# Four graph layers on 64 graphs: layer 0 normalised from a transposed input, layer 3's softmax on broadcast rows, a new order of the engines' work

## The diff under test

The host also gives the input transposed (`xT_in`, features on the partitions). For pairs 2 to 31, negative mean and reciprocal deviation of each node are written to a scratch tensor in HBM and read back onto all 128 partitions as rows (`m0_rows`); GpSimd adds and multiplies `xT0` with them, and the result takes the place of the transposed tile in PSUM. Layer 3's scores are turned by broadcast transposes, so that every partition has the row; the maximum and the sum are taken on all partitions, the exponential of the column is taken by itself, and the second transpose is gone. The row sums of alpha come from a scalar_tensor_tensor with the small constant added afterwards. PSUM banks are dealt out anew, some tiles share places, and each engine has one order for steps 10 to 27 and lists of their own for the steps before and behind them.

```diff
...
-STAGES = 9
+STEADY_FROM, STEADY_TO = 10, 28
+TURNS_BY_DMA = 2
...
+        xT0 = sb("xT0", 2, C, G, N)
+        norm_parts0 = sb("norm_parts0", 2, G, 2)
+        negmean0, rstd0 = norm_parts0[:, :, :, 0], norm_parts0[:, :, :, 1]
...
+        m0_rows = sb("m0_rows", 2, N * G * 2)
...
+        m0_scratch = nc.dram_tensor("m0_scratch", (2, N * G * 2), F32, kind="Internal").ap()
...
-        w3row = psum[0:G, 1, 0:N]
-        w3col = psum[:, 3, 0:G]
...
+        w3row = psum[:, 2, 0:G * N]
...
+        def turned0(p, s):
+
+            return turn0 if p < TURNS_BY_DMA else normed0T[:, s].rearrange("p c j n -> p c (j n)")
+
+        def row0(s, v):
+
+            return (m0_rows[:, s].rearrange("p (n j v) -> p v j n", j=G, v=2)[:, v]
+                    .unsqueeze(1).broadcast_to([P, C, G, N]))
...
+                last = sync.dma_start(xT0[:, s], xT_in[p])
+                last.then_inc(s_load_xT[s], 16)
...
+                sync.wait_ge(s_negmean0, p + 1)
+                last = sync.dma_start(m0_scratch[s].rearrange("(n j v) -> n j v", j=G, v=2), norm_parts0[:, s])
+                last.then_inc(s_m0_put[s], 16)
+
+            def do_m0_get(p):
+                s = p % 2
+                sync.wait_ge(s_m0_put[s], landed(p - 2))
+                last = sync.dma_start(m0_rows[:, s], m0_scratch[s].partition_broadcast(P))
+                last.then_inc(s_m0_get[s], 16)
...
+            for k in range(STEADY_FROM, STEADY_TO):
+                do_load_x(k)
+                do_m0_put(k - 1)
+                do_load_xT(k - 1)
+                do_m0_get(k - 1)
+                do_load_adjT0(k - 1)
+                do_load_adjT2(k - 5)
+                do_store(k - 9)
+                do_load_adj1(k - 3)
...
-                    last = pool.tensor_scalar(normed0[:, s, 0], x0[:, s, 0], negmean0[:, s, 0:1], rstd0[:, s, 0:1],
-                                              ALU.add, ALU.mult)
...
+            def do_centred0(p):
+                s = p % 2
+                pool.wait_ge(s_load_xT[s], landed(p - 2))
+                pool.wait_ge(s_m0_get[s], landed(p - 2))
+                last = pool.tensor_tensor(xT0[:, s], xT0[:, s], row0(s, 0), ALU.add)
+                last.then_inc(s_centred0, 1)
+
+            def do_normed0T(p):
+                s = p % 2
+                pool.wait_ge(s_centred0, p - 1)
+                last = pool.tensor_tensor(normed0T[:, s], xT0[:, s], row0(s, 1), ALU.mult)
+                last.then_inc(s_normed0T, 1)
...
+                last = act.activation(h_hi0[:, s], turned0(p, s), ACT.Relu)
+                last.then_inc(s_hi0, 1)
...
+                for j in range(G):
+                    last = act.activation(exp3[:, s, j], row[:, j], ACT.Exp, bias=negmax3[:, s, j:j + 1], accum_out=sum3[:, s, j:j + 1])
...
+                    last = act.activation(expcol3[:, s, j:j + 1], w3[:, s, j:j + 1], ACT.Exp, bias=negmax3[:, s, j:j + 1])
...
-                    last = pe.transpose(w3row, w3[:, s], ident[:, :])
...
+                    last = pe.transpose(w3row[:, N * j:N * (j + 1)], w3[:, s, j:j + 1].broadcast_to([N, P]), ident[:, :])
...
-                    last = pe.transpose(w3col, soft3[:, s], ident[0:G, 0:G])
...
+            for k in range(STEADY_FROM, STEADY_TO):
+                do_v2_hi(k - 7)
+                do_v2_lo(k - 7)
+                do_w3row(k - 8, s_h0, k - 2)
+                do_hop10_lo(k - 5)
+                do_keyq_hi(k - 3)
+                do_keyq_lo(k - 3)
+                do_val0_hi(k - 3, s_exp3, k - 7)
+                do_transT(k - 5)
+                do_val0_lo(k - 3)
+                do_wh1row(k - 6, s_keyq_out, k - 2)
+                do_turn1_0(k - 4, s_elu_pos, k - 6)
+                do_turn1_1(k - 4)
+                do_hop1_t(k - 5)
+                do_score0(k - 3)
+                do_hop2_hi(k - 4)
+                do_hop0_t(k - 5)
+                do_turn3_0(k - 7)
+                do_turn3_1(k - 7)
+                do_hop2_lo(k - 4)
+                do_mix0(k - 3)
+                do_vqk_hi(k - 7, s_x2, k - 4)
+                do_vqk_lo(k - 7)
+                do_sjrow(k - 4)
+                do_mixh(k - 6)
+                do_adjk(k - 7, s_x1, k - 2)
+                do_hop10_hi(k - 4)
...
-                        last = vec.tensor_tensor_reduce(alpha[:, s, j], exp1[:, s, j], adj1[:, s, j], 1.0, ROWSUM_EPS, ALU.mult, ALU.add,
-                                                        accum_out=rowsum1[:, s, j:j + 1])
...
+                    last = vec.scalar_tensor_tensor(alpha[:, s, j], exp1[:, s, j], 1.0, adj1[:, s, j], ALU.mult, ALU.mult,
+                                                    accum_out=rowsum1[:, s, j:j + 1])
...
+                last = vec.tensor_tensor(w3col_sb[:, s], expcol3[:, s], suminv3[:, s], ALU.mult)
+                last.then_inc(s_soft3, 1)
...
```

More of the change, by code:

```diff
@@ L28, with landed @@
 S_COLS = 1031
[L31 to L62, removed]
+def landed(p):
+    return 16 * (p // 2) + 16
 def accumulate(pe, out, terms, start=False, stop=False):
@@ new lines, in _ @@
+            do_rstd0(0)
+            do_norm0_1(0)
+            do_norm0_0(0)
+            do_rstd0(1)
+            do_norm0_0(1)
+            do_norm0_1(1)
+            do_xb(0)
+            do_xb(1)
+            do_att0(0)
+            do_rstd0(2)
+            do_xb(2)
+            do_rstd1(0)
+            do_norm1_1(0)
+            do_norm1_0(0)
+            do_rstd0(3)
+            do_centred0(2)
+            do_att0(1)
+            do_normed0T(2)
+            do_xb(3)
+            do_rstd0(4)
@@ L490, in _ @@
+            do_rstd2(31)
+            do_out(28)
+            do_out(29)
+            do_rstd3(30)
+            do_norm3_0(30)
+            do_norm3_1(30)
+            do_rstd3(31)
+            do_norm3_1(31)
+            do_norm3_0(31)
+            do_out(30)
+            do_out(31)
         @block.scalar
@@ new lines, in do_h0, with do_keyq_out @@
+            def do_h0(p):
+                s = p % 2
+                act.wait_ge(s_lo0, p + 1)
+                last = act.activation(h0[:, s], turned0(p, s), ACT.Relu)
+                last.then_inc(s_h0, 1)
+            def do_keyq_out(p):
+                s = p % 2
+                if p == 0:
+                    act.wait_ge(s_vectors, 1)
+                act.wait_ge(s_keyq_lo, p + 1)
+                for m in range(C):
+                    last = act.activation(keyq_sb[:, s, m, :], keyq[:, m, :], ACT.Identity, bias=vectors[:, m:m + 1])
+                last.then_inc(s_keyq_out, 1)
@@ new lines, in do_leaky1, with do_exp1 @@
+            def do_leaky1(p):
+                s = p % 2
+                act.wait_ge(s_sjrow, p + 1)
+                row = by_graph(sjrow)
+                for j in range(G):
+                    last = act.activation(leaky1[:, s, j], row[:, j], ACT.Prelu, bias=hop2_cols[:, s, 0, j:j + 1], alpha=SLOPE)
+                last.then_inc(s_leaky1, 1)
+            def do_exp1(p):
+                s = p % 2
+                act.wait_ge(s_leaky1, p + 1)
+                last = act.activation(exp1[:, s], leaky1[:, s], ACT.Exp)
+                last.then_inc(s_exp1, 1)
@@ new lines, in do_trans, with do_transT_up @@
+            def do_trans(p):
+                s = p % 2
+                act.wait_ge(s_rowinv1, p + 1)
+                for j in range(G):
+                    last = act.activation(trans[:, s, j], alpha[:, s, j], ACT.Identity, scale=rowinv1[:, s, j:j + 1])
+                last.then_inc(s_trans, 1)
+            def do_transT_up(p):
+                s = p % 2
+                act.wait_ge(s_transT, p + 1)
+                last = act.activation(transT_upper[:, s], transT, ACT.Copy)
+                last.then_inc(s_transT_up, 1)
@@ new lines, in do_hop1_up, with do_h2 @@
+            def do_hop1_up(p):
+                s = p % 2
+                act.wait_ge(s_hop1_t, p + 1)
+                last = act.activation(hop1_upper[:, s], hop10[:, :, 0:D], ACT.Copy)
+                last.then_inc(s_hop1_up, 1)
+            def do_h2(p):
+                s = p % 2
+                act.wait_ge(s_nbias2, p + 1)
+                for j in range(G):
+                    last = act.activation(h2[:, s, j], x2[:, s, j], ACT.Relu, bias=nbias2[:, s, j:j + 1], scale=rstd2[:, s, j:j + 1])
+                last.then_inc(s_h2, 1)
@@ new lines, in do_leaky2, with do_exp2 @@
+            def do_leaky2(p):
+                s = p % 2
+                act.wait_ge(s_z2, p + 1)
+                last = act.activation(leaky2[:, s], z2[:, s], ACT.Prelu, alpha=SLOPE)
+                last.then_inc(s_leaky2, 1)
+            def do_exp2(p):
+                s = p % 2
+                act.wait_ge(s_max2, p + 1)
+                for j in range(G):
+                    last = act.activation(exp2[:, s, j], leaky2[:, s, j], ACT.Exp, bias=negmax2[:, s, j:j + 1],
+                                          accum_out=sum2[:, s, j:j + 1])
+                last.then_inc(s_exp2, 1)
@@ new lines, in do_att2, with do_mixh_up @@
+            def do_att2(p):
```

(318 more changed lines are left out.)

2730 lines of the change are left out of this document (1993 added, 737 removed).

## The program it belongs to

```python
h = jnp.maximum(_layernorm(x, axis=-1), 0.0)
x = x + _L0_gnn_ref(h, adj, ...)      # 64 graphs, 128 nodes, 256 features, float32
h = jnp.maximum(_layernorm(x, axis=-1), 0.0)
x = x + _L1_gnn_ref(h, adj, ...)
h = jnp.maximum(_layernorm(x, axis=-1), 0.0)
x = x + _L2_gnn_ref(h, adj, ...)
h = jnp.maximum(_layernorm(x, axis=-1), 0.0)
x = x + _L3_gnn_ref(h, adj, ...)

# layer 0: attention with exp, multiplied by adj
weight = adj * jnp.exp(jnp.einsum('bqd,bkd->bqk', query, keyt))
return jnp.einsum('bqk,bkd->bqd', weight / jnp.sum(weight, axis=2, keepdims=True), value)
# layer 1: alpha and its row sums, then three hops
alpha_matrix = A * jnp.exp(e)
transition = alpha_matrix / (jnp.sum(alpha_matrix, axis=-1, keepdims=True) + 1e-12)
for k in range(Wk.shape[0]):
    H = H + Xk @ Wk[k] + bk[k]
    Xk = jnp.einsum('bij,bjd->bid', transition, Xk)
# layer 3: a softmax over the nodes of one score a node
w = jnp.sum(scores * adj_matrix, axis=-1, keepdims=True)
w = jax.nn.softmax(w, axis=1)
return w * v
```

## The kernel as it stood

| what | value |
|---|---|
| time, median of 3 | 621.66 us (620.97 to 623.71) |
| profiled execution, its own time | 622.63 us |
| span of its trace | 620.9 us |
| TensorE matmul (PE) | 588.0 us busy, 95%, 4200 instructions |
| TensorE weight load (PEld) | 556.1 us, 90% |
| VectorE (DVE) | 510.7 us, 82%, 1907 instructions |
| ScalarE (ACT) | 430.0 us, 69%, 1253 instructions |
| GpSimd (POOL) | 332.3 us, 54%, 424 instructions |
| DMA | 33.10 MB, 16.7% of 16 engines' span on the main queue |

### Its profile

The page is one execution under the profiler, slowest core; times in us unless marked ns, Lnnn a source line. Parts: engine busy times, 40 slices in busy tenths (PEclk is TensorE's granted clock), DMA queues, the critical chain, the costliest instruction groups (busy, mean ns, idle before and its releaser), DMA issues. The chain is left out here.

```text
span 620.9 us, 12973 instructions
## 1 busy us (share of the span) xinstructions
PE 588.0 (95%) x4200; PEld 556.1 (90%) x4200; DVE 510.7 (82%) x1907; ACT 430.0 (69%) x1253; POOL 332.3 (54%) x424
## 2 busy tenths in 40 slices
PE   5989999999999999999999999999999999999754
PEld 4979999999999999999999999999999999988643
DVE  3478988898898888988988989889888898898841
ACT  2467767777777777777777777777777777777442
POOL 2554655665556656655566566555565665343222
PEclk9999999999999999999999999999999999999976
DMA  7211112110121211101111111011221110011100
GB/s 229 86 44 43 44 43 61 60 51 30 42 61 61 61 61 60 51 29 44 60 61 61 61 60 50 28 45 60 61 61 61 59 35 25 20 35 44 34 18 34
DMA packets 24767, 33.10 MB, mean 53 GB/s; under 512 B 2806, under 2 KB 15484, under 8 KB 24700
## 3 DMA queue, kind: packets, MB, share of 16 engines
q1 hardware_dynamic: 24700, 32.27, 16.7%
HBM read 23.87 MB, written 8.39 MB: 52 GB/s over the span
## 5 line engine op out<-in xcount | busy, mean ns | idle before, releaser
L73 PE MATMUL psum<-w_hi,h_hi 128*128 128x258 f32 (+2 forms) x512 | 165.6, 339 | 4.6 <-DVE w_lo L1012 2.5
L73 PE MATMUL psum<-w_lo,h_hi 128*128 128x258 f32 (+2 forms) x512 | 158.8, 328 | 0.0
L73 PE MATMUL psum<-w_hi,h_lo 128*128 128x258 f32 (+2 forms) x512 | 107.9, 335 | 0.0
L73 PEld LDWEIGHTS psum<-w_hi,h_hi 128*128 128x128 f32 x512 | 97.9, 191 | 11.1 <-DVE w_lo L1012 2.7
L73 PEld LDWEIGHTS psum<-w_lo,h_hi 128*128 128x128 f32 x512 | 98.2, 192 | 5.5
L424 POOL TENSOR_TENSOR rstd<-vareps,minus_half 128x2 f32<-128x2 f32 x32 | 22.1, 692 | 104.5 <-DVE vareps L1117 99.5
L73 PEld LDWEIGHTS psum<-w_hi,h_lo 128*128 128x128 f32 x512 | 75.7, 191 | 1.3
L479 POOL TENSOR_TENSOR y<-scaled,x 128x512 f32<-128x512 f32 x32 | 40.9, 1279 | 60.7 <-ACT scaled L658 60.7
L465 POOL TENSOR_TENSOR xb<-x,value_bias 128x512 f32<-128x512 f32 x32 | 41.0, 1281 | 46.8 <-DVE x L1185 41.8
L1258 DVE CUSTOM_DVE_ANT_0 alpha<-exp,adj 128x128 f32<-128x128 f32 x64 | 39.3, 648 | 22.6 <-ACT exp L664 22.6
L554 ACT ACTIVATE hop_upper<-psum 128x512 fp32r<-128x512 f32 x32 | 19.2, 599 | 43.3 <-PE psum L732 43.3
(11 more groups left out here) (158 smaller groups left out, 1899.9 us busy)
## 6 DMA issues: line engine op xcount, KB each, us to landing
x<-x_in SPq DMA_DIRECT2D x32, 256.0 KB, 3.5
adjT<-adjT_in SPq DMA_DIRECT2D x64, 128.0 KB, 2.2
y_out<-y SPq DMA_DIRECT2D x32, 256.0 KB, 2.4
adj<-adj_in SPq DMA_DIRECT2D x32, 128.0 KB, 2.1
w_all<-weights_in SPq DMA_DIRECT2D x1, 770.0 KB, 7.6
w_all<-weights_in SPq DMA_DIRECT2D x1, 640.0 KB, 7.2
w_setup<-setup_in SPq DMA_DIRECT2D x1, 517.0 KB, 5.6
w_setup<-setup_in SPq DMA_DIRECT2D x1, 514.0 KB, 4.5
```

The lines of the kernel that those rows point to most:

```text
L73: last = pe.matmul(out, a, b, start=(start and n == 0), stop=(stop and n == len(steps) - 1))
```

## A guess before measuring

The prediction took TensorE to bound the kernel, busy for all 200 us from 220 to 420 us. From 622 us it took 16 for TensorE's work and 7 for the ends, about 599 us, range 586 to 613.

## Timing with the edit

Run time went up by 3.5%.

The changed kernel takes 644.31 us (median of 4, 643.54 to 644.51), the kernel before 622.68 us in the same runs: a ratio of 1.0347, 95% interval 1.0316 to 1.0378. The forecast was 599 us, range 586 to 613. The profiled execution took 644.51 us, its trace spans 642.7 us.

What follows compares the result with a forecast made beforehand.

Steps and rivals of the forecast that it cites:

- the ends: Filling and last 41 us, TensorE busy for only 21 of these: separate order there should win back an estimated 7 us.
- 1.4 us more a pair out of 7 us idle: GpSimd: loses two normalisations, gains a 128x512 add and multiply at 1.28 us each; about 1.4 us more, within idle time.
- the strongest way to the slower side: Added GpSimd operations run at half speed or hold VectorE up, 15.7 us a pair passing 18; about 635 us; slower 0.10.
- Alpha, forecast to get cheaper: VectorE's alpha, 0.65 to 0.7 us twice a pair, should get cheaper; no size of the saving given.
- TensorE's share: Layer 0's four transposes and the softmax column's turn leave TensorE, less added costs: 0.55 us a pair, times 30: 16 us.
- the doubling that the prediction held possible: GpSimd's two added operations, reading strided broadcast rows, might run at half speed; estimated otherwise at 1.28 us each.

## Afterwards

### Why the prediction was wrong

The forecast was 599 us: 16 us from TensorE and 7 us from the ends taken off 622. It came to 644.31 us, 21.6 us more than before.

**Main cause.** A step is the time from one pair to the next in the middle of the run. In the changed kernel GpSimd adds and multiplies layer 0's transposed input in two operations of 1.5 to 1.6 us a step. Two VectorE operations that read two SBUF operands start inside them and don't get done before they are over; the wait is counted as VectorE's busy time. The sum x3 that layer 3 starts from (128x512) takes on the mean 1.98 us instead of 0.68, and the softmax column of layer 3 (128x2) 0.97 instead of 0.15 without them. That makes VectorE, busy for 198 of 200 us, the bound of a step, and a step 18.08 us long instead of 17.75.

With the two GpSimd operations cut to four columns (the narrow operations, below) the kernel took 619.07 us, 25.2 less, and a step 17.25. Without touching GpSimd, by giving x3 one operand from PSUM, it took 634.19 us; with the add moved to a place in GpSimd's list where VectorE has no such operation, and everything computed, 635.16 us. In both x3 went back to 0.69 us. So for 9 to 10 of the 25.2 us the meeting itself is shown to be the cause. For the rest it is shown that the two operations cost it; that they do so by holding up the softmax column and operations in the filling and emptying of the pipeline is likely, but no run tried it. In the last two runs a step took 17.58 and 17.59 us; what still holds it 0.33 us above 17.25 stays open.

Two more VectorE operations wait in the changed kernel, for GpSimd additions that were there before: nbias, a 128x2 product of layer 2 (0.87 us instead of 0.15), and the lower part of layer 0's split operand (1.13 instead of 0.67). The second is a consequence of the change too: before, it read the transposed tile from PSUM, now it reads the result from SBUF and so has two SBUF operands. The four waits come to an estimated 3.3 us a step (each mean less its length where it runs free). The kernel before had an estimated 1.4 us of such waits, in two operations that run free in the changed kernel.

The Trainium skill, SBUF — State Buffer, § Who interferes with whom, says that a VectorE instruction with two SBUF inputs contends with a GpSimd instruction that reads SBUF, and that the port pair which the two engines share is an exclusive lock. By that rule x3 can wait with two SBUF operands and not with one; the traces agree, 1.98 us against 0.69 beside the same GpSimd add.

**The step that failed: "1.4 us more a pair out of 7 us idle".** The prediction took GpSimd's added work as free because GpSimd has idle time, and kept TensorE as the bound. GpSimd has the time (it is busy for 130 of 200 us), and its own cost was not far off: 3.1 us in place of the 1.1 us of the two normalisations, 2.0 more. But the price was paid by VectorE, which took TensorE's place as the bound. The prediction did name this as the strongest way to the slower side, GpSimd holding VectorE up, with a step past 18 us and 635 us in all, and gave the slower side one chance in ten; the step came to 18.08 us, and the 635 had no loss in the filling of the pipeline in it (10.8 us, below). The trace of the kernel before held the sign: the two instructions of alpha (layer 1's product of exp and adj, 128x128 each), alike in work, took 1.12 and 0.28 us in one step, the first beside a GpSimd addition, and a 128x2 addition took 0.71 us beside a GpSimd product where its like took 0.14. The alpha lines (VectorE, then the GpSimd addition they meet, of the kernel before):

```profile
311.72 1.12 DVE L1258 CUSTOM_DVE_ANT_0 alpha<-exp,adj 128x128 f32<-128x128 f32 x1 [0.84 <-ACT exp L664]
...
312.77 0.28 DVE L1258 CUSTOM_DVE_ANT_0 alpha<-exp,adj 128x128 f32<-128x128 f32 x1
```

```profile
311.42 1.28 POOL L479 TENSOR_TENSOR y<-scaled,x 128x512 f32<-128x512 f32 x1 [1.61 <-ACT scaled L658]
```

Alpha, forecast to get cheaper, fell to 0.28 us each, but an unhindered alpha took that before too: what went was its wait, and other operations wait instead.

**TensorE's share was right in size, and hidden.** Taking the transposes off TensorE was forecast to save 0.55 us a pair (the parts that the prediction lists add up to 0.62 to 0.69). A step was 17.75 us before, and 17.25 us with the two GpSimd operations cut to four columns and TensorE busy throughout: 0.50 us, the new order included. In the changed kernel none of it could be seen, because TensorE no longer set the step.

**The ends: 7 us forecast as a gain, a loss of 16.6 us measured.** The ends are the filling of the pipeline, up to the output of pair 3, and the emptying, from pair 19 on. The term rested on TensorE's idle time there (21 of the last 41 us busy); that order lists made for the ends would use it was assumed.

The fill lost 10.8 us, and two things lie in it. One is a load: pair 1's input was issued behind the weights and landed at 18 us, and VectorE and ScalarE, which take their lists in order, had its statistics ahead of what pair 0's first products need. TensorE began on them at 21.1 us instead of 14.0. With that load alone put ahead of the weights the first output came 7.8 us earlier and the kernel took 637.34 us, 7.0 less. The other is the main cause again: with the narrow GpSimd operations alone pair 3 came out 6.5 us earlier (in that profiled execution pair 1's input also landed 1.5 us sooner). TensorE's granted clock, which fell to its lower level while it waited, seems a small part of it: in the profile with x3's operand from PSUM, and the same late load, it was 1.00 for the first 40 us, and pair 3 came out only 1.0 us earlier.

The emptying lost 5.8 us (187.3 us against 181.5). With the narrow GpSimd operations it took 181.2 us, so its loss too hangs on them; but with shorter steps in it, it should have come out some us below 181.5. Which list eats that was not tried.

With the early load and the narrow operations together the kernel took 612.13 us, and the single gains, 25.2 and 7.0, add up to the difference of 32.2 to the changed kernel. So the change without its two faults is worth 622.75 - 612.13 = 10.6 us, not 23: in the profiles 8.0 us in 16 steps, and 2.4 at the ends where 7 were forecast. That is an upper bound, since the narrow operations leave layer 0's normalisation out. With everything computed, the moved add and the early load together would come to an estimated 628 us (635.16 less 7.0), still behind the kernel before; that was not run. Nor was it tried what the three other waiting operations cost each by itself.

### What to carry to other kernels

Idle time on GpSimd is not free room: before work goes there, look at which VectorE operations read two SBUF operands and when they run, and put it where they don't, or give them an operand from PSUM; moving one add by half a step was worth 9 us here. Look also at which operation loses its PSUM operand when work leaves TensorE: layer 0's lower part did, and went from 0.67 to 1.13 us. An operation far too long for its size, or two alike of unlike length, was a wait in disguise here, although the engine showed no idle time. When the first steps are reordered, list what each in-order engine meets first and when its data lands: one input issued behind the weights cost 7 us that never came back.

### What was not expected of the hardware

GpSimd's operations with broadcast rows of stride 16 bytes took 1.52 to 1.58 us where nothing delayed them, against 1.28 to 1.31 us for additions of the same size with plain operands, not the doubling that the prediction held possible.

The hold-up goes the other way too. In the kernel before, GpSimd's two normalisations of layer 1, alike in work, took 1.36 and 0.56 us; the first starts while VectorE is in a row of operations with two SBUF operands (the `w_setup` products of layer 2) and ends 0.27 us after the last of them:

```profile
L399 POOL TENSOR_SCALAR normed<-x,negmean,rstd 128x256 f32<-128x256 f32 x11 | 15.0, 1361 | 2.2 <-POOL rstd L485 2.2
...
L404 POOL TENSOR_SCALAR normed<-x,negmean,rstd 128x256 f32<-128x256 f32 x11 | 6.1, 555 | 0.0
```

And not only operations with two SBUF tensors wait: a 128x2 addition of a constant, with one, took 0.71 us in the kernel before while GpSimd ran (VectorE's line, then GpSimd's), and 0.14 us in the changed kernel, where it has another place:

```profile
316.04 0.71 DVE L1050 TENSOR_SCALAR vareps<-moments 128x2 f32<-128x2 f32 x1
```

```profile
316.00 0.73 POOL L412 TENSOR_TENSOR att<-exp,adjT 128x256 f32<-128x256 f32 x1
```

The same section of the Trainium skill says that tensor_scalar, too, can run in a mode that takes the shared ports when its operands allow it; the 0.71 us agree with that, though no trace shows the mode itself.
